# Residual weights in another PSUM bank, the flag ahead of the last pair, and announced branches

### What does this kernel compute?

```python
h = layernorm(x) * (1 + ca) + sa
x = x + ga * mamba(h)         # in_proj, conv of 4 taps, softplus step, scan with 16 states, gate, out_proj
h = layernorm(x) * (1 + cb) + sb
x = x + gb * moe(h)           # sigmoid router, best 4 of 16 experts from 2 of 4 groups, 2 shared units, SiLU gate
```

### What was edited?

1. `ps_wres` moves from bank 6, which DVE reads for `uB_far`, to bank 0, which DVE has read for `uB_near`; PE no longer waits for `uB_far` ahead of the residual weights. The `zeros` products behind it go to bank 4, and their counts are 6, 2, 2, 2, 8 where they were 2, 3, 3, 10.
2. The two products of x itself stand ahead of the wait for `w_skip`; the `x2` products of `t_one` move behind the variance product.
3. `project_down` runs two pairs behind `gate_up` where it ran three behind; the check product stands ahead of the last `project_down`; DVE interleaves its sums with the last `raw` products, adds GpSimd's part one pair earlier and raises the flag ahead of the last pair. ACT's four weighings go behind SiLU 5, 6, 6 and 7 where they went behind 5, 6, 7 and 8.
4. The branch on the flag jumps straight to the end when the flag is zero, and is announced with a hint ahead of `tail(0)` on each engine.

`low_weights` is the same in both kernels.

```diff
+WEIGHED_BEHIND = {5: (1,), 6: (2, 3), 7: (4,)}
-        ps_wres, ps_bound = bank[6], bank[5]
+        ps_wres, ps_bound = bank[0], bank[5]
+        ps_idle = bank[4]
...
-            with engine.If(failed != 0):
+            engine.br_cond(failed == 0, on_true=f"end_{name}", on_false=f"general_{name}").branch_hint(ahead)
+            with nc.body(f"general_{name}", valid_engines=[engine.engine]):
                 for r in range(1, CHUNKS + 1):
                     run(r)
+                engine.br(f"end_{name}")
+            nc.switch_bb(f"end_{name}")
...
                     pool_wait("scaled1")
-                    dve_wait("uB_far")
                     pe.wait_ge(w_late, 16)
...
                     bound_products(0)
+                    mm(ps_xc2, center[:], x[:, OWN_COLS], stop=False)
+                    mm(ps_x2, ident[:], x[:, OWN_COLS], stop=False)
+                    dve_wait("uzS")
+                    zeros(ps_idle, WARM[1])
                     act_wait("w_skip")
-                    pool_wait("uz")
-                    mm(ps_xc2, center[:], x[:, OWN_COLS], stop=False)
...
                     last.then_inc(mid_pe.step("xc"), 1)
-                    for m in range(TILES):
-                        mm(ps_x2, w_res[:, m, 1], t_one[:, m], start=False, stop=False)
...
                     mm(ps_var2, ones[:], sq2[:]).then_inc(mid_pe.step("var"), 1)
+                    if t == 0:
+                        for m in range(TILES):
+                            mm(ps_x2, w_res[:, m, 1], t_one[:, m], start=False, stop=False)
...
-                    gate_up(t, 3)
-                    for q in range(4, PAIRS):
+                    for q in range(3, PAIRS):
                         gate_up(t, q)
-                        project_down(t, q - 3)
-                    for q in range(PAIRS - 3, PAIRS):
+                        project_down(t, q - 2)
+                    for q in range(PAIRS - 2, PAIRS):
+                        if q == PAIRS - 1 and t == 0:
+                            pe.wait_ge(check_dve, CHECK_STEPS)
+                            pe.wait_ge(sg_ready, PAIRS - 1)
+                            mm(ps_check[0:1, 0:1], bound[:, 16:17], ones[:, 0:1]).then_inc(check_pe, 1)
                         project_down(t, q)
...
                 own_scan()
+                ahead = pe.mark_branch_hint_location()
                 tail(0)
-                general_path(pe, run)
+                general_path(pe, run, ahead)
...
                     raw(t, 7)
+                    weigh(t, WEIGHED + 1)
                     raw(t, 8)
-                    for q in range(WEIGHED + 1, PAIRS):
-                        if q == PAIRS - 1:
-                            add_routed(t)
-                        weigh(t, q)
+                    weigh(t, WEIGHED + 2)
+                    add_routed(t)
+                    weigh(t, WEIGHED + 3)
+                    if t == 0:
+                        raise_flag()
+                    weigh(t, WEIGHED + 4)
...
-WARM = [2, 3, 3, 10]
+WARM = [6, 2, 2, 2, 8]
```

More of the change, by code:

```diff
@@ L278, in start_run, with general_path @@
                 engine.wait_ge(run_done, r - 1)
-        def general_path(engine, run):
+        def general_path(engine, run, ahead):
+            name = engine.engine.name
             engine.wait_ge(flag_ready, 1)
             failed = engine.value_load(flag[0:1, 0:1])
-            with engine.If(failed != 0):
+            engine.br_cond(failed == 0, on_true=f"end_{name}", on_false=f"general_{name}").branch_hint(ahead)
+            with nc.body(f"general_{name}", valid_engines=[engine.engine]):
                 for r in range(1, CHUNKS + 1):
                     run(r)
+                engine.br(f"end_{name}")
+            nc.switch_bb(f"end_{name}")
         with nc.Block() as block:
@@ L319, in _ @@
                 load(w_down, "w_down", w_big[2])
+                ahead = sp.mark_branch_hint_location()
                 store(0)
-                general_path(sp, run)
+                general_path(sp, run, ahead)
                 sp.wait_ge(out_done, SUB * 16)
@@ L452, in own_scan @@
                     bound_products(0)
+                    mm(ps_xc2, center[:], x[:, OWN_COLS], stop=False)
+                    mm(ps_x2, ident[:], x[:, OWN_COLS], stop=False)
+                    dve_wait("uzS")
+                    zeros(ps_idle, WARM[1])
                     act_wait("w_skip")
-                    pool_wait("uz")
-                    mm(ps_xc2, center[:], x[:, OWN_COLS], stop=False)
                     for m in range(TILES):
                         mm(ps_xc2, w_skip[:, m, 0], uz[:, m], start=False, stop=False)
-                    mm(ps_x2, ident[:], x[:, OWN_COLS], stop=False)
                     for m in range(TILES):
@@ L461, in own_scan @@
                     bound_products(1)
-                    zeros(bank[0], WARM[1])
+                    zeros(ps_idle, WARM[2])
                     dve_wait("t_direct")
@@ L467, in own_scan @@
                         mm(ps_x2, w_res[:, m, 1], t_direct[:, m], start=False, stop=False)
-                    zeros(bank[0], WARM[2])
+                    zeros(ps_idle, WARM[3])
                     for m in range(TILES):
@@ L546, in tail @@
                     mm(ps_var2, ones[:], sq2[:]).then_inc(mid_pe.step("var"), 1)
+                    if t == 0:
+                        for m in range(TILES):
+                            mm(ps_x2, w_res[:, m, 1], t_one[:, m], start=False, stop=False)
                     mm(ps_x2, w_res[:, 1, 1], residue[:, 1], start=False).then_inc(mid_pe.step("x2"), 1)
                     if t == 0:
-                        zeros(bank[0], WARM[3])
+                        zeros(bank[0], WARM[4])
                     pe.wait_ge(mid_act.sem, mid_act.done("h", t))
@@ L781, in tail @@
                             nc.scalar.copy(unrouted[:], ps_acc).then_inc(unrouted_ready, 1)
-                        if q >= PAIRS - WEIGHED:
-                            weigh(t, q - PAIRS + WEIGHED + 1)
+                        for weighed_pair in WEIGHED_BEHIND.get(q, ()):
+                            weigh(t, weighed_pair)
                 def run(r):
@@ L825, in _ @@
                 own_run()
+                ahead = act.mark_branch_hint_location()
                 tail(0)
-                general_path(act, run)
+                general_path(act, run, ahead)
             @block.gpsimd
@@ L911, in _ @@
                 low_weights()
+                ahead = pool.mark_branch_hint_location()
                 tail(0)
-                general_path(pool, run)
+                general_path(pool, run, ahead)
             @block.vector
@@ L1231, in weigh @@
                             at = (2 * (q - 1 - WEIGHED) + i) * SUB + s
+                            if at == 4 * SUB:
+                                dve.wait_ge(all_summed, t + 1)
                             if at >= SUB:
@@ L1240, in add_routed @@
                     dve.wait_ge(routed_ready, (t + 1) * WEIGHED)
-                    dve.wait_ge(summed, t * LAST_STEPS + LAST_STEPS - 2 * SUB)
+                    dve.wait_ge(summed, t * LAST_STEPS + 4 * SUB)
                     V.tensor_add(so_far, so_far, routed[:]).then_inc(all_summed, 1)
-                    dve.wait_ge(all_summed, t + 1)
                 def tail(t, check):
@@ L1287, in tail @@
                         V.tensor_mul(out_sb[:, s], so_far[:, s * DM:(s + 1) * DM], gb_row).then_inc(out_ready, 1)
-                    if t == 0:
-                        raise_flag()
                 def run(r):
@@ L1369, in _ @@
                 own_scan(check)
+                ahead = dve.mark_branch_hint_location()
                 tail(0, check)
-                general_path(dve, run)
+                general_path(dve, run, ahead)
     return nc
```

### What did one profiled run look like?

One profiled execution on the slowest core, in us unless ns is written; L12 is line 12 of the kernel. 1 busy time (PEld: TensorE's weight loads), 2 busy tenths in 40 slices (PEclk: granted clock), 3 DMA queues, 4 the chain that ended last, 5 costly groups with the idle time before them and its releaser, 6 DMA issues.

```text
span 80.3 us, 1380 instructions; the slowest of 8 cores (77.6 to 80.3 us)
## 1 busy us (share of the span) xinstructions
PE 64.9 (81%) x368; PEld 52.9 (66%) x368; DVE 48.1 (60%) x132; ACT 37.3 (46%) x77; POOL 26.4 (33%) x40
## 2 busy tenths in 40 slices
PE   3998999999995019499999999899999999990000
PEld 1343978877772018478987866899999999990000
DVE  0002598852799987399910008777897798698500
ACT  0603895489779101999400144932432876700000
POOL 4200000005669200074799999100000045480000
PEclk9999999999999985555699999999999999999975
DMA  0798399999700000000000000000000000000110
GB/s 0 110 293 257 98 248 285 280 303 345 297 4 0 0 0 0 0 0 0 0 4 0 0 0 0 0 8 0 0 0 4 0 0 8 0 0 0 32 50 8
DMA packets 1964, 5.28 MB, mean 66 GB/s; under 512 B 352, under 2 KB 1120, under 8 KB 1568
## 3 DMA queue, kind: packets, MB, share of 16 engines
q1 hardware_dynamic: 1520, 4.89, 20.7%
q10 hardware_dynamic: 432, 0.26, 1.2%
HBM read 5.02 MB, written 0.13 MB: 64 GB/s over the span
## 4 chain that ended last, share of the span: by engine, by line
PE 64%; DVE 11%; issue 7%; DMA 6%; ACT 2%; ACTq 1%; DVEq 0%
PE bank L327 64%; DMA cvec<-cvec_in 6%; DVE unrouted L1236 2%; DVE v_base L1023 1%; DVE h_lo L1254 1%; DVE h_hi L1252 1%; DVE uB L1088 1%; DVE zC L1083 1%; DVE uC L1079 1%; DVE v_base L1030 1%; ACT w_skip L731 1%; DVE xs L1250 1%; ACT sq L762 1%; DVE unrouted L1242 1%; ACT sq L764 1%
## 5 line engine op out<-in xcount | busy, mean ns | idle before, releaser
L327 PE MATMUL bank<-warm 128*128 128x512 bf16 x30 | 9.5, 461 | 1.3 <-DVE warm L1041 1.3
L899 POOL TENSOR_TENSOR weighed<-weighed 128x512 f32<-128x512 f32 x3 | 3.9, 1294 | 16.8 <-ACT weighed L754 16.8
L327 PE MATMUL bank<-w_down,work 128*128 128x128 f32 x72 | 9.0, 275 | 0.0
L778 ACT ACTIVATE work<-bank 128x512 f32<-128x512 f32 x9 | 5.4, 601 | 7.3 <-PE bank L327 7.3
L327 PEld LDWEIGHTS bank<-w_down,work 128*128 128x128 f32 x72 | 8.5, 192 | 0.0
L1222 DVE TENSOR_TENSOR work<-work,bank 128x512 f32<-128x512 f32 x9 | 6.2, 685 | 1.6 <-ACT work L778 1.0
L327 PEld LDWEIGHTS bank<-warm 128*128 128x128 bf16 x30 | 3.3, 116 | 5.3 <-issue 3.5
L891 POOL TENSOR_TENSOR w_gate_lo<-w_gate,w_gate_hi 128x384 fp32r<-128x384 f32 x6 | 6.3, 1046 | 1.5 <-DVE scale L1111 1.5
L891 POOL TENSOR_TENSOR w_up_lo<-w_up,w_up_hi 128x384 fp32r<-128x384 f32 x6 | 6.0, 1002 | 0.0
L874 POOL TENSOR_SCALAR A_neg<-A_pos 128x32 f32<-128x32 f32 x1 | 0.3, 292 | 16.3 <-ACT A_pos L717 16.3
L327 PE MATMUL bank<-scaled,lates 128*128 128x256 f32 x4 | 2.0, 666 | 4.5 <-DVE uB L1088 4.5
(11 more groups left out here) (195 smaller groups left out, 161.7 us busy)
## 6 DMA issues: line engine op xcount, KB each, us to landing
w_gate<-w_gate_in SPq DMA_DIRECT2D x1, 1152.0 KB, 8.7
w_up<-w_up_in SPq DMA_DIRECT2D x1, 1152.0 KB, 12.0
w_down<-w_down_in SPq DMA_DIRECT2D x1, 1152.0 KB, 14.4
lates<-lates_in SPq DMA_DIRECT2D x1, 272.0 KB, 5.7
setup<-setup_in SPq DMA_DIRECT2D x1, 263.0 KB, 4.9
w_mod<-w_mod_in SPq DMA_DIRECT2D x1, 256.0 KB, 5.0
projs<-projs_in SPq DMA_DIRECT2D x1, 144.0 KB, 5.0
x_sb<-x ACTq DMA_DIRECT2D x1, 128.0 KB, 4.3
```

Of the source, the lines that this page charges most:

```text
L327: return nc.tensor.matmul(out, lhsT, rhs, start=start, stop=stop)
L778: A(sg[:, q % SG_RING], ps_g[q % 2][:], ACT.Silu).then_inc(sg_ready, 1)
L899: G.tensor_add(weighed[:, 0], weighed[:, 0], weighed[:, q]).then_inc(routed_ready, 1)
```

### How long did it take before?

| what | us |
|---|---|
| median of 3 runs | 81.89 |
| lowest, highest | 81.65, 87.25 |
| profiled execution, its own time | 82.11 |
| span of its slowest core (core 2) | 80.3 |
| spans of all cores | 77.6 to 80.3 |
| DVE writes the last of `out_sb`, starting at 74.75 | 0.48 |
| DVE writes the flag, starting at 75.15 | 0.14 |

### What was expected?

The prediction took TensorE, at half clock, to bound the kernel where the change acts. Its sum was 81.9 - 7.5 + 0.5 - 1.2 - 1.7 = 72.0 us, with a range of 70.0 to 75.5.

### What happened to the run time?

Faster: a run takes 5.6% less time than it did.

The kernel after takes 77.68 us (median; 77.36 to 78.53) where the kernel before takes 82.08 us on the same chip: a ratio of 0.944, 95% interval 0.939 to 0.949, so 5.6% faster. The forecast was 72.0 us with a range of 70.0 to 75.5; the time lies above it, and the kernel gained 4.4 us where 9.9 were forecast. The profiled execution took 77.36 us; its cores span 74.6 to 75.7 us. The ratios here leave out slow executions, above all those in which one die took longer on a lower clock, so they are not quite the quotients of the medians.

A forecast was written before the change was run, and what follows sets the result against it.

The forecast's parts named there:

- First stage: 7.5 us off the path: First stage: freed TensorE wait, full clock throughout, square starting near 38 us instead of 45.4; 7.5 us off.
- the unlikely case: TensorE's gap near 31 us lowers the clock, most of 7.5 us stays; with branch stalls about 84 us; slower: 0.02.
- GpSimd's low halves may delay the routing weights; I charge 0.5 us.: Expert stage: GpSimd's low halves now overlap the router on VectorE and may delay the routing weights; 0.5 us added.
- VectorE's sums start earlier: 1.2 us off.: End of the expert stage: earlier VectorE sums leave less behind the last down product; 1.2 us off.
- 1.7 us off at the end.: Kernel end: earlier flag and shorter branch remove most of SyncE's 3.0 us wait for TensorE's queue; 1.7 us off.

### Why the forecast missed, and what the change did

The main cause of the gain is the freed wait of TensorE. Before, it idled 4.5 us for VectorE's uB_far, only because the residual weights were written into the bank that uB_far is read from, and its granted clock then stood at 0.50 for about 10 us on six of eight cores. With that bank choice and its wait put back alone the kernel takes 0.980 of the time before instead of 0.944; with it made alone on the kernel before it takes 0.953. The other edits alone are worth 2 points. Among them the reordering of the first stage shows most clearly: with the old bank and the new order the low clock lasted about 3 us on seven cores, and the square (ScalarE's first step of the norm, which ends the first stage) started at 41.8 us instead of 44.5. The end of the kernel was 1.0 us shorter in that run, and the expert stage 1.2 us longer. So the bank and the reordering share the first stage's gain, and by the kernel's time the bank has the larger share. The forecast had the mechanism and the direction, and it was 5.7 us too low. Step by step, with medians over the cores:

- **"First stage: 7.5 us off the path", full clock throughout.** The forecast took the square from 45.4 to near 38 us. This is the step that failed. It was 4.0 us. TensorE waits 2.4 us, now for the bound from VectorE, and the clock falls behind that gap on seven of eight cores; there the t_direct products take 3.18 us instead of 1.89 (core 5). With nine constant products in the gap the clock stayed at 1.00 on all cores and the square started 1.7 us earlier. The forecast knew of this gap and put it under the unlikely case. A further 0.9 us came from reading the profiled core 2, where the square started at 45.4, while the median core stood at 44.5. The last 0.8 us is that even at full clock the square starts at 38.8 and not near 38.
- **"GpSimd's low halves may delay the routing weights; I charge 0.5 us."** Right mechanism, too small. Before, TensorE was late, and GpSimd went on for only 1.6 to 3.3 us after VectorE had begun the high half of its own data (h_hi), which stands ahead of the router; after, it is 3.4 to 6.8 us. On core 5 a router step of 32 elements in each partition takes 0.98 us instead of 0.18, and h_hi 1.11 instead of 0.35, as the run with GpSimd's work cut to one column shows. It costs 0.8 us in the expert stage after (26.6 against 25.8), and 1.8 us when the clock gap is filled as well (27.6 against 25.8). So it takes back more than half of what the filled gap gains in the first stage, and filling the gap alone left the ratio at 0.945. The Trainium skill, page "SBUF — State Buffer", section "SBUF: two separate sides", says that VectorE and GpSimd share a pair of ports under an exclusive lock held for a whole instruction, where VectorE's instruction has two inputs in SBUF (against one of GpSimd's that reads SBUF) or runs in a two-port mode. The trace agrees in size: GpSimd's pieces last 1.0 us, and the stretched VectorE steps take 0.86 to 1.11 us, while the reciprocal among them, with one input, takes 0.35 us beside GpSimd and without.
- **"VectorE's sums start earlier: 1.2 us off."** Wrong, it was nothing. From the end of the last down product to the last multiply it took 3.0 us before and 2.97 after, on all eight cores. VectorE is in arrears when the last pairs come: behind the check, the products of the last two pairs and the sums stand in one nearly full queue, from 65.0 us to the last multiply at 71.7. TensorE even waits for it (0.38 us ahead of the last down product). At full clock and with GpSimd's work cut, the new order takes 25.8 us from the first gate product to the last multiply, where the kernel before took 25.4: of the 1.2 us that the expert stage lost, 0.4 is left. On a chip at 0.81 of the clock both orders take the same, 27.6 and 27.7 us, but there TensorE is busy throughout and bounds the stretch. The old order with the longer overlap, at full clock, was not run.
- **"1.7 us off at the end."** Nearly held: from the last multiply to the end of the span 3.5 us instead of 5.0 (3.5 to 4.0 over all profiled executions with both edits). But its reason was only half seen. The announcement of the branch (the hint) without the early flag and the early flag without the hint each bring 1.4 us (5.3 us before them on that chip, then 3.8 and 3.9), so one of the two is nearly spare. What is left is the store, and with the early flag its second half is issued later (2.39 us for both issues on core 5, where they took 0.82 before). The Trainium skill, page "Runtime: NRT & Kernel Launch", section "Instruction fetch mechanics", says that a taken branch to a place outside the fetched window stalls for a fetch by DMA. The waits would fit that: SyncE waited 2.6 to 3.5 us for TensorE before on all eight cores, and 0.2 us after; no run here shows that a fetch fills the wait. What delays the second store behind the early branch was not tried.

Together: -4.1 + 1.2 - 1.5 = -4.4 us, as measured for the kernel. The lost clock and GpSimd's overlap hide each other, as single cores show: in the kernel after, the one core that kept the full clock through the gap had a span of 74.8 us, no better than the median core's 74.9. With GpSimd's work cut, the one core that kept it had 72.6 us. What both give the whole kernel is not settled. The run with both taken away was 1.2 points faster than the kernel after on the same chip, with overlapping intervals, while four of its cores were granted 0.81 of the clock in the front and the other four 0.81 in the expert stage.

### What carries over to other kernels?

Ask of every idle stretch of TensorE ahead of dense work what its wait protects: here it was only a bank shared with an unrelated reader, and the lost clock cost about as much again as the idle time (an estimate: half of about 10 us at half rate, against 4.5 us idle). When one wait is freed, look for the next one in the same queue before counting on full clock, and ask which engine's work the earlier start will now run beside: VectorE beside GpSimd gave back more than half of what the filled gap won. A reordering in front of an engine whose queue is full brought nothing here, and of two edits for one wait (hint and early flag) one may do.

### What did the runs show of the hardware?

- The same gap of 2.4 us costs the cores of one execution unequal amounts. On core 1 the granted clock stayed at 1.00 and the square starts at 38.8 us; on core 2 it stood at 0.50 for about 7 us and the square starts at 41.5, although all cores reach the gap within 1.4 us of each other. With the gap filled the spread is 0.7 us.
- Two executions of the kernel after have nearly the same time with different splits (gates at 44.9 and 43.6 us, 26.6 and 27.5 us behind them); the second was granted 0.81 in its front, and its gap was shorter.
- On one of the three chips the profiled executions were granted 0.81 of TensorE's full clock from about 16 us on; the kernel before took 86.70 us there against 81.58 and 82.70 elsewhere. On another, single stretches of 0.81 came and went by die: 17 to 32 us on cores 4 to 7, and 56 to 68 us on cores 0 to 3.
- The second of two stores was issued in 0.4 to 0.6 us or in 1.2 to 2.0 us where the flag was raised early, and in 0.38 us on all cores of the three profiled executions that raised it last.
